# The first chain's first layer: who adds the feed-forward rows to the normalized rows

### Which function is being tuned?

```python
enc = q
for i in range(L):
    enc = _mha_layer(q, k, v, Wq[i], bq[i], Wk[i], bk[i], Wv[i], bv[i], gamma[i], beta[i])
    enc = jax.nn.leaky_relu(enc @ Wff[i] + bff[i], negative_slope=0.2) + enc
    q, k, v = (enc, enc, enc)
return enc
```

### What was edited?

For the first chain's first layer alone, VectorE adds the two rows of each half right after it has leaked that half. GpSimd leaves out the two adds of this unit and makes the low parts as before. All other units are as before.

```diff
+        def hurried(u):
+
+            return u.l == 0 and u.c == 0
...
-                for m in range(DT):
-                    pool.wait_ge(ffl_rd, u.n * DT + (m + 1))
-                    pool.tensor_tensor((final if last else enc_t[u.c])[:, m, :], ff[:, m, :], ln_t[:, m, :], ALU.add).then_inc(enc_rd, 1)
+                if not hurried(u):
+                    for m in range(DT):
+                        pool.wait_ge(ffl_rd, u.n * DT + (m + 1))
+                        pool.tensor_tensor((final if last else enc_t[u.c])[:, m, :], ff[:, m, :], ln_t[:, m, :], ALU.add).then_inc(enc_rd, 1)
...
                     dve.scalar_tensor_tensor(ff[:, m, :], ff[:, m, :], LEAK, ff[:, m, :], ALU.mult, ALU.max).then_inc(ffl_rd, 1)
+                    if hurried(u):
+                        dve.wait_ge(ffl_rd, u.n * DT + (m + 1))
+                        dve.tensor_tensor(enc_t[u.c][:, m, :], ff[:, m, :], ln_t[:, m, :], ALU.add).then_inc(enc_rd, 1)
```

### What does the profiler show before the change?

The page is one execution under the profiler, slowest core; times in us unless marked ns, Lnnn a source line. Parts: engine busy times, 40 slices in busy tenths (PEclk is TensorE's granted clock), DMA queues, the critical chain, the costliest instruction groups (busy, mean ns, idle before and its releaser), DMA issues.

```text
span 2669.0 us, 72142 instructions
## 1 busy us (share of the span) xinstructions
PE 2628.8 (98%) x21760; PEld 2286.0 (86%) x21760; DVE 2270.7 (85%) x8415; ACT 2047.6 (77%) x7617; POOL 1098.5 (41%) x1540
## 2 busy tenths in 40 slices
PE   7999999999999999999999999999999999999998
PEld 6888888888888888888888888888888888888886
DVE  6888888888888888888888888888888888888887
ACT  4777777777777777777777777777777777777776
POOL 3343434343443434343434444343434344444332
PEclk9999999999999999999999999999999999999999
DMA  3010100000000101000000001010000000000000
GB/s 99 8 32 2 33 6 28 16 18 17 18 27 8 33 1 33 6 28 10 25 17 18 27 8 33 2 33 6 29 6 28 16 18 27 8 20 14 14 2 17
DMA packets 62526, 52.72 MB, mean 20 GB/s; under 512 B 20450, under 2 KB 62114, under 8 KB 62116
## 3 DMA queue, kind: packets, MB, share of 16 engines
q1 hardware_dynamic: 62116, 47.69, 6.0%
HBM read 30.89 MB, written 16.78 MB: 18 GB/s over the span
## 4 chain that ended last, share of the span: by engine, by line
PE 90%; ACT 4%; DVE 3%; issue 1%; POOL 1%; DMA 1%; SPq 0%; POOLq 0%; DVEq 0%; ACTq 0%
PE ps L532 15%; PE ps L534 13%; PE ps L533 12%; PE ps L677 12%; PE ps L711 11%; PE ps L696 10%; PE ps L718 4%; PE ps L737 3%; PE ps L612 3%; PE ps L600 2%; PE ps L632 2%; PE ps L556 2%; ACT prob L847 1%; PE ps L661 1%; PE ps L566 1%
## 5 line engine op out<-in xcount | busy, mean ns | idle before, releaser
L847 ACT ACTIVATE prob<-ps,nmax 128x256 f32<-128x256 f32 (+1 forms) x1536 | 627.2, 431 | 49.3 <-DVE nmax L1043 49.2
L1043 DVE TENSOR_REDUCE nmax<-ps 128x2 f32<-128x512 f32 (+1 forms) x768 | 397.7, 559 | 25.5 <-PE ps L677 17.4
L847 ACT ACTIVATION_READ_ACCUMULATOR prob<-ps,nmax 128x1 f32 x1536 | 327.7, 213 | 0.0
L696 PE MATMUL ps<-ident,prob 128*128 128x128 f32 (+1 forms) x2560 | 318.6, 275 | 5.0 <-ACT prob L847 4.5
L696 PEld LDWEIGHTS ps<-ident,prob 128*128 128x128 f32 (+1 forms) x2560 | 283.8, 142 | 16.8 <-ACT prob L847 9.9
L875 ACT ACTIVATE ff<-ps,cols 128x256 f32<-128x256 f32 x384 | 182.1, 474 | 145.7 <-PE ps L534 138.6
L532 PE MATMUL ps<-ln_hi,w_hi 128*128 128x256 f32 x768 | 249.6, 325 | 2.4 <-DVE ln_lo L1116 2.4
L921 POOL TENSOR_TENSOR kt_a<-kt_raw,keep_row 128x256 f32<-128x256 f32 (+1 forms) x126 | 76.7, 631 | 336.8 <-ACT keep_row L832 336.8
L534 PE MATMUL ps<-ln_hi,w_lo 128*128 128x256 f32 x768 | 215.3, 280 | 0.0
L533 PE MATMUL ps<-ln_lo,w_hi 128*128 128x256 f32 x768 | 215.1, 280 | 0.0
L862 ACT ACTIVATE ln_t<-ps,cols 128x256 f32<-128x256 f32 x384 | 209.4, 639 | 4.8 <-PE ps L737 4.8
(11 more groups left out here) (315 smaller groups left out, 9190.7 us busy)
## 6 DMA issues: line engine op xcount, KB each, us to landing
out_t<-final SPq DMA_DIRECT2D x64, 256.0 KB, 2.2
xt_a<-in_x_t SPq DMA_DIRECT2D x21, 256.0 KB
xt_b<-in_x_t SPq DMA_DIRECT2D x21, 256.0 KB
xt_c<-in_x_t SPq DMA_DIRECT2D x21, 256.0 KB
prob_t<-in_w_qkvf SPq DMA_DIRECT2D x6, 512.0 KB, 4.0
ct_a<-in_ctx_t SPq DMA_DIRECT2D x21, 77.0 KB
cn_a<-in_ctx_n SPq DMA_DIRECT2D x21, 77.0 KB
ct_b<-in_ctx_t SPq DMA_DIRECT2D x21, 77.0 KB
```

Of the source, the lines that this page charges most:

```text
L696: mm = pe.transpose(bank2(j)[0:n, b, s * P:(s + 1) * P], prob[:, s, j, t:t + n], ident[:])
L847: act.activation(prob[:, s, j, 0:n], bank2(2 * s + j // 2)[:, j % 2, 0:n], ACT.Exp, bias=nmax[:, s, j:j + 1], accum_out=p_sum[:, s, j:j + ...
L1043: dve.tensor_reduce(nmax[:, s, 2 * pair:2 * pair + 2], bank2(2 * s + pair)[:, :, 0:n], AX.X, ALU.max, negate=True).then_inc(max_rd, 1)
```

### How fast was the old version?

| what | value |
|---|---|
| time, median of 3 | 2674.85 us (2671.43 to 2678.02) |
| profiled execution, its own time | 2671.12 us |
| profiled execution, span | 2669.0 us |
| TensorE (PE) busy | 2628.8 us, 98% |
| VectorE (DVE) busy | 2270.7 us, 85% |
| ScalarE (ACT) busy | 2047.6 us, 77% |
| GpSimd (POOL) busy | 1098.5 us, 41% |
| TensorE's share of the chain that ended last | 90% |
| GpSimd's add of half the encoded rows of chain a (median) | 0.731 us, 84 times |

### What was predicted before the run?

The prediction took TensorE to bound the kernel: 0.23 + 0.18 = 0.41 us in each of 21 rounds, 8.6 us, less 0.3 us, gave about 8.3 us less, 2666.5 us, range 2660.5 to 2674.

### Faster or slower?

The edit hardly moved the run time (-0.49%).

| | before | after |
|---|---|---|
| time, median of 5 | 2674.55 us (2671.43 to 2678.02) | 2660.16 us (2657.98 to 2662.07) |
| ratio | | 0.9951, 95% interval 0.994 to 0.9961 |
| profiled execution, time and span | 2671.12 and 2669.0 us | 2659.93 and 2657.8 us |
| TensorE busy | 2628.8 us | 2620.8 us |
| VectorE busy | 2270.7 us | 2276.0 us |

The kernel is faster by 14.4 us in the medians and by 11.2 us in the two profiled executions. VectorE took over 42 adds, and yet it is busy only 5.3 us longer: its leaks together fell from 171.2 to 162.2 us, since the second one of each changed unit no longer runs beside a GpSimd add.

The account below looks back on a forecast made before the run.

Parts of the forecast that it names:

- VectorE's leak and adds would be cheap: End of each round's third period: VectorE's add costs about 0.45 us, its leak without GpSimd beside it little more than 0.42.
- VectorE's maximum behind them: Before the fourth period's first softmax: the maximum slips by about 0.1 us, to 1046.27, still ahead of the softmax.
- both of TensorE's waits: TensorE's waits for ScalarE's exponentials (0.23 us) and natural rows (0.18 us) close: 0.41 us in each of 21 rounds, 8.6 us.
- the leak would be freed of GpSimd's add: VectorE's leak of the second half, 0.87 us beside GpSimd's add, should cost little more than 0.42 us without it.
- the 0.45 us forecast: ScalarE's first softmax of the fourth period, behind its copy of the encoded rows, starts about 0.45 us sooner.
- The 0.3 us taken off for what comes back elsewhere: Deduction of 0.3 us from the 8.6 us gain, for time that comes back in other periods.
- The fear that VectorE's adds push the statistics back: VectorE's adds delay first-score maxima and layer statistics 0.3 us a round, about 2681 us; slower by over 0.3%: chance 0.06.

### Why the prediction came out as it did

**The main cause.** The gain comes from ScalarE's place in line. At the end of period 2 of each round ScalarE copies the encoded rows of the first chain and then, in its fixed order, makes the exponentials of the next unit. TensorE waits for these at its turn, where it transposes the probabilities, and after that for ScalarE's copies of the same chain's natural (not transposed) rows, before the keys. The add that was moved stood in front of the copy. With the copy alone freed of its wait, GpSimd still adding and VectorE's leak still at 0.87 us, the kernel took 2660.03 us against 2675.38 us, ratio 0.9945. That is as much as the change gives. Start by start, TensorE gained 0.60 us in period 3 of each round there and 0.61 us with the change, over 21 rounds 12.6 and 12.8 us.

**What those runs do not settle.** The same change made for the second chain shortened a round by only 0.05 us, and its trace by 1.3 us, but its median was 5.7 us below that of the kernel before. So some 4 us of a difference between medians need not come from ScalarE's order at all. The same holds for the 3 us or so by which the gain in the medians exceeds the gain in the traces, with the change (14.4 against 11.2 us) and with the copy alone freed (15.4 against 12.0 us). What the start times show is the 12.6 to 12.8 us.

**What was right.** The prediction said that VectorE's leak and adds would be cheap and that VectorE's maximum behind them would slip by only 0.1 us and stay ahead of the softmax. They took 0.42 us each, and the maximum starts 1042.07 - 1040.50 = 1.57 us behind ScalarE's second bias row, where it started 1045.84 - 1044.29 = 1.55 us behind it before. The prediction said that both of TensorE's waits, 0.23 us at the turn and 0.18 us before the keys, would close, and both did. It said that the leak would be freed of GpSimd's add. The Trainium skill, page "SBUF — State Buffer", section "Who interferes with whom", says that a VectorE instruction with two inputs in SBUF contends with a GpSimd instruction that reads SBUF. The trace agrees: the leak is 0.87 us where GpSimd adds beside it and 0.42 us where it does not.

**What was mis-sized.** The forecast was 8.3 us less, 2666.5 us; it came to 14.4 us less, 2660.16 us, 0.3 us below the range's lower end of 2660.5. The forecast started from 2674.85 us; the measured ratio of 0.9951 on that is 2661.7 us, at the low end of the range. That the result lies so close to the range is in part luck, since the first two errors below have opposite signs. Three things were off.

1. The sum counted two gaps, 0.23 + 0.18 = 0.41 us a round. Start by start, three stretches of period 3 got shorter: queries to turn by 0.18 us, turn to the first normalized row by 0.32 us, normalized rows to the first key by 0.11 us, 0.61 us a round. The largest was not in the sum: inside the row of eight weight loads of the turn, which lasted 1.13 us and now lasts 0.91 us, TensorE waited again for each later head's exponential. A bracket on a gathered row shows only the idle time ahead of its first instruction. This wait closed because the softmax starts 0.63 us sooner and not the 0.45 us forecast; the copy starts 0.65 us sooner against the bias row, and the exponential starts 0.35 us behind the copy's start, as it did before (0.33 us), and not 0.42 us behind it as I took it. It starts 0.03 us behind the end of VectorE's maximum, so an earlier copy would not have brought more: with the copy wholly freed of the add it started at the same place, 1.91 against 1.92 us behind the bias row.
2. The 0.3 us taken off for what comes back elsewhere was far too little. 2.7 us came back where TensorE branches to the start of its loop: the branch took 0.7 us in the median before and 1.8 us after, and the work queued ahead, which lasts 1.87 us from the branch's start, no longer covers it every time. The profile puts this gap down to ScalarE's exponential, but the one that the first load needs had been done for over a microsecond, and every late load starts 0.27 or 0.28 us behind the branch's end. Gain and loss, 12.8 - 2.7 = 10.1 us, are most of the 11.2 us between the two traces.
3. The baseline was not what the trace showed. The trace that I read was of an execution of the kernel before at 2671.12 us, faster than all of 18 further ones, whose median is 2675.38 us. Two more traces of it, at 2675.57 and 2677.97 us, show where slower ones lose it: 1.9 and 2.0 us behind the loop's branch, and 2.5 and 5.3 us in one and two stretches at half the granted clock. The trace of the kernel after has no such stretch there. I see in this the 3.2 us between the traces' 11.2 us and the medians' 14.4 us, but one trace does not show that the kernel after has fewer such stretches in general.

The fear that VectorE's adds push the statistics back and cost 0.3 us a round, 2681 us, did not come true: the only new wait of TensorE's matmuls for VectorE is one of 0.3 us, once, for the moved add, where it had waited 0.7 us for GpSimd's.

**What stays open.** The first open point is why TensorE's branch is long. It is long with the change (median 1.8 us) and with VectorE adding only the second half (1.8 us), short with the copy alone freed (0.5 us) and with the change made for the second chain instead (0.5 us), and both within one execution of the kernel before. The number of instructions does not decide it, since the change for the second chain has the same. The Trainium skill, page "Runtime: NRT & Kernel Launch", section "Instruction fetch mechanics", says that a taken branch whose target lies outside the stretch of code at hand has to fetch it first, a stall. The traces show instruction packets at this place. Each of the seven traces, three of the kernel before and four of changed ones, has 16 branches that jump back. In all 45 of these that took 1.5 us or more, a 16 KB packet of instruction queue q8 starts 0.2 to 0.8 us ahead of the branch, and the branch ends 1.35 to 1.55 us after this packet has landed. Ahead of the 67 shorter ones the last such packet to land had started 1.5 us or more before the branch. So a long branch goes with a late packet; the traces do not tell what the packet holds, nor why it is late in some kernels and executions. The second open point is the change for the second chain, which shortened a round by 0.05 us and yet came out 5.7 us faster in the medians.

### What carries over to other kernels?

When an engine works in a fixed order, a copy that waits for a slow producer holds up all that stands behind it; to find what a producer is worth, free the one consumer of its wait and leave the rest. Move such an add only where the engine that sets the pace waits behind it: the same change one period later shortened the round by a tenth as much. Look also at what else the consumer waits for: here the maximum was ready 0.03 us ahead of the exponential, so nothing more was to be had. Compare the start times of the bounding engine's instructions one by one, since gathered rows hide waits inside them, and look at more than one trace before taking microseconds from it.

### What did the runs show of the hardware?

- A loop branch of TensorE that jumped back took 0.35 to 2.4 us in one and the same program. The work queued ahead lasts 1.87 us from the branch's start, and only the excess costs time. Every one of 1.5 us or more ended 1.35 to 1.55 us after a 16 KB packet of instruction queue q8 had landed. ScalarE's and GpSimd's branches took 0.05 to 0.07 us in both kernels.
- A two-input VectorE pass over 128x256 elements took 0.42 us alone and 0.87 us beside a GpSimd add of 0.73 us that had started 0.14 us earlier.
- One stretch of some 7 us at a granted clock of 0.51, behind one in which TensorE was busy 1.98 of 4 us, put TensorE about 2.5 us back. In the first trace of the kernel before the same place, with TensorE again busy 1.98 of 4 us, was passed at 1.00.
